# A graph layer on one core: nine instead of twenty-three key tiles multiplied beside the feature products

## Chip, cores and metric

The kernel runs on one core of one Trainium2 chip. The metric is the device time of one execution in microseconds. Several executions were timed; one more was taken with a profile, and all rows below are from that one.

## The reference, cut to what matters

```python
xn = layernorm(x)                                        # x: 6250 nodes x 256
h = (xn @ W).reshape(-1, 4, 64)                          # "feature products"
e = leaky_relu((h*att_src).sum(-1)[src] + (h*att_dst).sum(-1)[dst])   # 106250 edges, sorted by dst
alpha = softmax of e over the edges of each dst
gnn = sigmoid(segment_sum(alpha * h[src], dst) + bias)
q, k, v = split(xn @ Wqkv)                               # "key products" are the k third
k = softmax(k, axis=nodes)                               # over all nodes, for each of 256 columns
mix = ((q @ (k.T @ v per head)) * sigmoid(gelu(LN(xn) @ Wg1) @ Wg2)) @ Wproj
x = x + gnn + mix
x = x + ffn(layernorm(x)) for the nodes of the upper half by a routing score
```

The softmax of the keys runs over all nodes, so the maximum over all 49 tiles of 128 nodes has to be known before the first exponential of a key.

## The kernel before, in words

The 6250 nodes lie in 49 tiles of 128 (`NT`). A prologue makes, for every tile, the features `h` with their score columns (256 + 8 columns, kept in PSUM by `products`, copied out by VectorE for even tiles in `evacuate` and by ScalarE for odd tiles in `body`, stored to `feat_d` in DRAM by SyncE in pairs of tiles) and the target scores, which ScalarE stores in three parts to `adst_d` in pieces of 24 bytes (`store_targets`, L591). From the 15th pair on, SyncE also issues one clearing store to `parts_d` per pair (`clear`, L280).

TensorE runs the 49 feature products in order (L646). Behind the products of tiles 3, 5, 7, ... it also multiplies one key tile (L657), as long as the key tile's number is below `EARLY`: `key_beside(i)` gives key tile (i - 3) / 2 for odd i. ScalarE moves that key tile to `big` with its scale (L580), and VectorE takes it into the running maximum `rmax` (L469).

The remaining key tiles, `EARLY` to 48, come after the prologue, in a stage of their own: `key_products` on TensorE (L1994, two PSUM banks, so that tile i waits until tile i - 2 has been moved), `key_tile` on ScalarE (L1670, in a loop of two tiles a turn) and `maximum_of` on VectorE (L1113, in such a loop too). VectorE's loop stands behind `one_hots(0, 0)` (L1201), which waits for the lists read back from DRAM.

The key stage meets the first step of the edge loop at one place, written by hand into `key_products`:

```python
for i in range(EARLY, NT):
    if i == EARLY + 12:
        scores(0, 0)
    if i >= 2:
        pe.wait_ge(S("keys_kept"), i - 1)
```

`scores(0, 0)` (L1804) waits for rows of `adst_d` (L991) that SyncE can ask for only when all three stores of target scores have landed.

GpSimd waits until all feature stores have landed (L375), then gathers rows of `feat_d` by indirect DMA, one instruction for 128 edges (L693): 16 for step 0, then, once `scores(0, 0)` is done, four for step 1 and two more; then it waits for `turn_scores` of step 0 (L1820). The edge loop has 52 steps; step 0 begins on VectorE with `target_scores(0)` (L1237), which in the program stands behind all of `maximum_of`. Later steps carry the rest of the model (the key exponentials from step 0 on, the merge, the mixer and the feed-forward layer, each some steps behind), and an ending selects the nodes by bisection and writes the result.

Of the kernel before, what the change touches and what calls it, by code (L numbers as in the profile page):

```python
# [45 lines left out]
def sweep(eng, lo, hi, peel, rest, body, n=2):  # L46


    i = lo
    while i < hi and (i < lo + peel or i % n):  # L50
        body(i, i % n)
        i += 1
    times = max(hi - rest - i, 0) // n
    if times < 2:
        times = 0
    else:
        with eng.Fori(i // n, i // n + times) as some:
            for u in range(n):
                body(some * n + u, u)
    for i in range(i + n * times, hi):  # L60
        body(i, i % n)
# [12 lines left out]
def gps_layer(nc, x, xt, src, dst, srct, curt, nxtt, curn, nxtn, curp, basep, ends, first, W, att, Wqkv, Wproj, Wg1, Wg2,  # L74
# [16 lines left out]
    RUNS = GE * 2 // P  # L91
    LP = NI * IE // (RUNS * P)
    CLEARED = 8
    EARLY = 23
    PRO_ROOTS = 4

    with ExitStack() as ctx:
# [143 lines left out]
        prod_bank = lambda i: bank[(2, 3, 6, 7)[i % 4]]  # L241
        key_beside = lambda i: (i - 3) // 2 if i >= 3 and i % 2 and (i - 3) // 2 < EARLY else None
        feature_weights = [(wa_s[:, :, 0:C], W), (sa, att.to_broadcast([P, 2 * C]).rearrange("p (u c) -> p u c", u=2))]
# [623 lines left out]
        def steps(eng, parts_of_body):  # L867

            loop_from = LAG_OUT + 2 + (LAG_OUT % 2)

            def body(k, u):
                for lo, hi, f in parts_of_body:
                    if lo <= (k if isinstance(k, int) else loop_from) < hi:
                        f(k - lo, (u - lo) % 2)
            for k in range(loop_from):
                body(k, k % 2)
            loop_to = NI - 2 - NI % 2
            with eng.Fori(loop_from // 2, loop_to // 2) as half:  # L880
                for u in range(2):
                    body(half * 2 + u, u)
            for k in range(loop_to, NI):
                body(k, k % 2)
# [45 lines left out]
        with nc.Block() as block:  # L930
# [170 lines left out]
            def _(dve):  # L1101
# [95 lines left out]
                def one_hots(k, u):  # L1197
                    dve.wait_ge(S("dlb_in"), 32 * k + 32)
                    if not known_below(k, 1):
                        dve.wait_ge(S("scores_done"), k)  # L1200
                    V.tensor_scalar(hotT, dlb, iota_win[:, 0:1], None, ALU.is_equal  # L1201
                                    ).then_inc(S("hotT_made"), 1)
# [347 lines left out]
                one_hots(0, 0)  # L1550
                sweep(dve, EARLY, NT, 1, 0, maximum_of)
                steps(dve, [EDGES(target_scores), EDGES(edge_hots), EDGES(scores), OUT(outputs), FOLD(fold_totals), MERGE(scale_hidden),
# [8 lines left out]
            def _(act):  # L1561
# [123 lines left out]

                sweep(act, EARLY, NT, 1, 0, key_tile)
                steps(act, [EDGES(exps), MERGE(merge_exp), HALF(hidden), MERGE(gate_hidden), LOAD_MIXER(load_mixer), MAXIMUM(logarithms), CONTEXT(context), SUM(root_table), EDGES(keep_sums),
# [5 lines left out]
            def _(pe):  # L1693
# [101 lines left out]
                def scores(k, u):  # L1795

                    pe.wait_ge(S("hotT_made"), k + 1)
                    pe.wait_ge(S(f"stat_in{u}"), 32 * (k - u) + 64)
                    if not known_below(k, 1):
                        pe.wait_ge(S("maxcol_made"), k)  # L1800
                    for n in range(NB):
                        for j in range(TG):
                            q = j * GI + 2 * n
                            mm = T.matmul(bk_e[:, q * SPLIT:(q + 2) * SPLIT], hotT[:, (n * TG + j) * P:(n * TG + j + 1) * P],  # L1804
                                          stat[:, u, n, :], start=True, stop=True)
                    mm.then_inc(S("scores_done"), 1)
# [180 lines left out]
                def key_products():  # L1987
# [5 lines that stand above are left out]
                        for t in range(CT):  # L1993
                            mm = T.matmul(bank[5 + i % 2][:, 0:C], xnT[:, i, t * P:(t + 1) * P], wk_s[:, t, :],  # L1994
                                          start=(t == 0), stop=(t == CT - 1))
                        mm.then_inc(S("keys_done"), 1)
# [92 lines left out]
```

## Time and profile before

| what | us |
|---|---|
| median of 3 runs | 1617.0 |
| the three runs | 1606.4, 1617.0, 1617.68 |
| the profiled execution: its time | 1609.76 |
| its span, first to last instruction | 1607.9 |
| mean granted clock of TensorE, share of full speed | 0.815 |

Times in the rows are in microseconds from the start of the span unless marked ns. The prologue ends near 91 us, the key stage at 144 us, and the edge loop with its ending takes the other 1460 us.

### The profile page before, as it was taken

To read this page: it belongs to the slowest core of one execution; us is meant where nothing else is said; L and a number is where in the kernel's file an instruction comes from. 1 tells how busy PE (TensorE), PEld (TensorE's weight loads), DVE (VectorE), ACT (ScalarE), POOL (GpSimd) and SP (SyncE) were. 2 spreads that over 40 slices of the span, in tenths; PEclk is the share of its full clock that TensorE was granted. 3 is DMA by queue.
4 is the path that set the end of the run, shared out by engine and by line. 5 is a ranking of instruction groups with operands and counts; after the bars stand their busy time and mean duration, and the time that the engine had idled before them with its cause. 6 is when DMAs were issued, how large, how long until landed. Compare 5 with 4: busy or idle time off the path is not lost.

```text
span 1607.9 us, 24126 instructions
## 1 busy us (share of the span) xinstructions
PE 1133.8 (71%) x5823; PEld 857.2 (53%) x5823; DVE 1011.9 (63%) x2596; ACT 561.5 (35%) x1193; POOL 809.7 (50%) x876
## 2 busy tenths in 40 slices
PE   5964766657687667776776776677777766777886
PEld 4853545435465445554554554555555555555665
DVE  5823564666666567665756565666567666766778
ACT  2532321224343333342433233433433343434431
POOL 1244655565665555556555655565556556555300
PEclk9986889658888778878877887788778777977879
DMA  9883555555544444444544444445445544554314
GB/s 371 218 193 117 162 158 152 131 146 133 137 127 130 127 124 120 130 122 120 127 131 111 123 126 126 126 122 133 121 119 132 136 114 124 133 134 114 83 28 160
DMA packets 155498, 218.64 MB, mean 136 GB/s; under 512 B 46681, under 2 KB 117517, under 8 KB 155453
## 3 DMA queue, kind: packets, MB, share of 16 engines
q0 software_dynamic: 39984, 110.94, 27.5%
q1 hardware_dynamic: 106080, 96.41, 21.3%
q10 hardware_dynamic: 9389, 10.78, 2.2%
q8 instruction: 18, 0.29, 0.1%
q14 instruction: 27, 0.22, 0.0%
HBM read 174.14 MB, written 43.88 MB: 136 GB/s over the span
## 4 chain that ended last, share of the span: by engine, by line
issue 29%; PE 15%; SPq 15%; another core or an unknown queue 13%; DVE 12%; ACT 9%; DMA 5%; DVEq 0%; ACTq 0%
SPq L1017 4%; PE bank L1869 4%; PE bank L646 3%; SPq L991 2%; DVE ring L1297 2%; PE bank L1700 2%; DMA parts<-parts_d 2%; ACT L1608 2%; PE bank L1906 1%; ACT L1591 1%; DVE bank L1265 1%; DMA parts_d<-wout 1%; ACT L1637 1%; ACT hT L1637 1%
## 5 line engine op out<-in xcount | busy, mean ns | idle before, releaser
L693 POOL DMA_INDIRECT ring<-feat_d,idx x832 | 793.6, 954 | 631.0 <-issue 231.9
L1869 PE MATMUL bank<-ring,hot 128*64 128x265 f32 x1664 | 264.0, 462 | 156.6 <-DVE ring L1297 117.8
L1869 PEld LDWEIGHTS bank<-ring,hot 128*64 128x64 f32 x1664 | 162.5, 164 | 240.3 <-issue 120.9
L1906 PE MATMUL bank<-late,w_s 128*128 128x256 f32 x768 | 247.5, 487 | 0.4 <-ACT hT L1637 0.4
L1297 DVE TENSOR_TENSOR ring<-ring,bank 128x1024 f32<-128x1024 f32 x208 | 239.9, 1216 | 2.7 <-issue 1.7
L1906 PEld LDWEIGHTS bank<-late,w_s 128*128 128x128 f32 x768 | 196.6, 260 | 41.9 <-ACT hT L1637 0.5
L1841 PE MATMUL bank<-w_s,hT 128*128 128x256 f32 x720 | 170.0, 391 | 1.2 <-ACT hT L1665 1.2
L1578 ACT ACTIVATE bank<-diff 128x64 f32<-128x64 f32 x52 | 11.8, 228 | 404.3 <-DVE diff L1281 283.5
L1841 PEld LDWEIGHTS bank<-w_s,hT 128*128 128x128 f32 x720 | 137.2, 195 | 20.2 <-ACT hT L1665 1.4
L1820 PE MATMUL bank<-ident,lk 128*16 128x128 f32 x208 | 41.4, 337 | 124.1 <-issue 86.0
L1637 ACT ACTIVATE hT<-bank,cols 128x256 f32<-128x256 f32 x192 | 76.0, 474 | 150.4 <-remote 111.7
L1265 DVE TENSOR_TENSOR_SCAN bank<-brk,bank 16x512 f32<-16x512 f32 x52 | 63.2, 1216 | 85.9 <-remote 64.8
L1277 DVE TENSOR_TENSOR ring<-bank,lastT 128x64 f32<-128x64 f32 x52 | 11.7, 225 | 159.3 <-remote 125.7
L1829 PE MATMUL bank<-ident,srow 16*128 16x16 f32 x208 | 33.1, 272 | 102.6 <-DVE srow L1268 58.5
L1829 PEld LDWEIGHTS bank<-ident,srow 16*128 16x128 f32 x208 | 28.7, 208 | 126.5 <-issue 126.5
L1882 PE MATMUL bank<-wproj_s,sc 128*128 128x256 f32 x196 | 89.4, 603 | 5.8 <-DVE sc L1185 3.1
L1820 PEld LDWEIGHTS bank<-ident,lk 128*16 128x16 f32 x208 | 17.5, 101 | 139.0 <-issue 94.3
L1618 ACT ACTIVATE sc<-bank,cols 128x128 f32<-128x128 f32 x98 | 30.6, 363 | 119.4 <-remote 82.1
L1212 DVE TENSOR_TENSOR hot<-bank,dlocT 128x512 f32<-128x512 f32 x104 | 66.4, 679 | 0.0
L1268 DVE TENSOR_TENSOR_SCAN srow<-brk,bank 16x512 f32<-16x512 f32 x52 | 62.8, 1207 | 1.8
L1608 ACT ACT_TABLE_LOAD x48 | 61.6, 1283 | 0.9
L1618 ACT ACT_TABLE_LOAD x47 | 60.3, 1283 | 0.8
(284 smaller groups left out, 1696.8 us busy)
## 6 DMA issues: line engine op xcount, KB each, us to landing
parts_d<-zero SPq DMA_DIRECT2D x59, 265.0 KB
parts_d<-wout SPq DMA_DIRECT2D x208, 66.2 KB
lists<-dloc_d SPq DMA_DIRECT2D x104, 128.0 KB
ring<-feat_d,idx POOLq DMA_INDIRECT x832
parts<-parts_d SPq DMA_DIRECT2D x49, 265.0 KB
three<-in_x SPq DMA_DIRECT2D x49, 128.0 KB
out<-xnT SPq DMA_DIRECT2D x5, 896.0 KB, 4.2
xnT<-in_xt ACTq DMA_DIRECT2D x4, 896.0 KB
```

The costliest lines, as they stand in the source:

```text
L693: pool.indirect_dma_start(out=ring[:, u * TI + q, 0:AW], out_offset=None, in_=feat_d, in_offset=bass.IndirectOffsetOnAxis(ap=idx[:, u, q:q ...
L1017: sp.dma_start(part_d[c][bass.ds(first[g], WIN), :], wout[c * WIN:(c + 1) * WIN, n, :]).then_inc(S(f"window_out{g % 2}"), 16)
L1212: V.tensor_tensor(hot[:, tiles, :], iota_ps.unsqueeze(1).to_broadcast([P, 2 * TG, WIN]), dlocT[:, bass.ds(k, 1), tiles].rearrange("p a q - ...
L1265: V.tensor_tensor_scan(bk_t[0:TI, :], brk[:, 0:GE], bk_t[0:TI, :], LOWEST, ALU.add, ALU.max).then_inc(S("forth_made"), 1)
L1297: V.tensor_tensor(feats, feats, ex[:, g * TG:(g + 1) * TG, :].unsqueeze(3) .to_broadcast([P, TG, HEADS, HD]), ALU.mult).then_inc(S("scaled ...
L1608: A.activation(hidT[:, u, :], rrow[:, u, :], ACT.Gelu, bias=b1col[:, 0:1]).then_inc(S("hidT_made"), 1)
L1618: a = A.activation(sc[:, u, t * P:(t + 1) * P], mixed[:, C + t * P:C + (t + 1) * P], ACT.Tanh, bias=hbg2[:, t:t + 1], scale=0.5)
L1637: A.activation(hT[:, 4 * u + m, :], bank[6 + m // 2][:, m % 2 * 2 * P:(m % 2 + 1) * 2 * P], ACT.Gelu_apprx_tanh, bias=b1_s[:, 4 * u + m:4 ...
L1841: mm = T.matmul(to, hT[:, m, lo:lo + P], w2_s[:, m, :], start=(m == 0), stop=(m == FT - 1))
L1869: mm = T.matmul(bank[2 + n][c * WIN:(c + 1) * WIN, 0:SW], hot[:, q, :], ring[:, u * TI + q, 0:SW], start=(j == 0), stop=(j == TG - 1))
L1882: mm = T.matmul(bk_t[:, 0:C], sc[:, u, t * P:(t + 1) * P], wproj_s[:, t, :], start=(t == 0), stop=(t == CT - 1))
L1906: mm = T.matmul(bank[6 + g][:, m % 2 * 2 * P:(m % 2 + 1) * 2 * P], w1_s[:, t, m * P:(m + 1) * P], xn2T[:, t, :], start=(t == 0), stop=(t = ...
```

## The change

One constant: `EARLY` is 9 and not 23.

```diff
     CLEARED = 8
-    EARLY = 23
+    EARLY = 9
     PRO_ROOTS = 4
```

Through `key_beside`, key tiles 9 to 22 are no longer multiplied, moved and compared beside feature tiles 21, 23, ..., 47. `key_products`, `key_tile` and `maximum_of` start at tile 9 and so take 40 tiles where they took 26. The place of `scores(0, 0)` moves with it: it stands ahead of key tile 21, where it stood ahead of tile 35; twelve key tiles are ahead of it as before, and 28 behind it, where there were 14.

## Rows read from the trace of the kernel before

**Rows 1.** The prologue and key stage in stretches: busy time (instructions), clock, DMA.

```profile
core 0: us, PE busy (x) PEld busy (x) DVE busy (x) ACT busy (x) POOL busy (x), PEclk, DMA share, GB/s
22.50:50.70 28.20, 28.20 (x118) 23.90 (x118) 25.09 (x96) 12.69 (x41) 9.28 (x20) 1.00 1.04 376
50.70:70.00 19.30, 19.30 (x90) 16.66 (x89) 17.68 (x55) 9.27 (x27) 0.00 (x0) 1.00 0.60 180
70.00:101.70 31.70, 28.64 (x128) 22.85 (x126) 12.34 (x40) 17.60 (x43) 4.69 (x10) 1.00 1.06 173
...
106.40:132.40 26.00, 8.62 (x28) 5.78 (x28) 2.98 (x7) 1.71 (x4) 17.66 (x19) 0.57 0.65 192
132.40:144.50 12.10, 10.48 (x36) 7.63 (x36) 4.63 (x12) 6.19 (x11) 0.00 (x0) 0.82 0.00 0
```

**Rows 2.** Chain that ended last, in order of time: start, length, what.

```profile
49.85 0.86 PE bank L657 x4
50.72 1.78 PE bank L646 x8
...
91.21 10.62 DMA adst_d<-adst_p
```

**Rows 3.** VectorE's maxima beside the features, as one stretch.

```profile
core 0: us, DVE busy (x), PEclk, DMA share, GB/s
22.00:90.00 68.00, 9.62 (x23) 1.00 0.94 272
```

**Rows 4.** DMA traffic from 70 to 101.7 us: queues and issues (KB, us to landing).

```profile
q1 hardware_dynamic: 4500, 4.53, 76.1%
q10 hardware_dynamic: 6612, 0.76, 27.7%
...
feat_d<-ring SPq DMA_DIRECT2D x1, 130.0 KB, 10.7
```

**Rows 5.** GpSimd in order of time: first and last of 22 gathers in a row.

```profile
101.67 1.03 POOL L693 DMA_INDIRECT ring<-feat_d,idx  x1 [19.07 <-issue]
...
128.60 0.94 POOL L693 DMA_INDIRECT ring<-feat_d,idx  x1 [0.30 <-issue]
```

**Rows 6.** TensorE in order of time, from the key stage to the keys' maximum.

```profile
106.39 0.37 PE L1804 MATMUL bank<-stat,lists 128*128 128x24 bf16 x8 [2.61 <-DMA stat<-adst_d]
106.60 4.27 PE L1994 MATMUL bank<-hT,xnT 128*128 128x256 f32 x12
...
133.00 10.48 PE L1994 MATMUL bank<-hT,xnT 128*128 128x256 f32 x36 [7.73 <-ACT big L1670]
...
159.44 0.42 PE L2002 MATMUL bank<-ident,rmax 128*128 128x128 f32 x2
```

**Rows 7.** ScalarE in order of time: key tiles 25, 34 to 38, 41 and 48.

```profile
95.42 0.56 ACT L1670 ACTIVATE big<-bank,padneg,roots 128x256 f32 x1 [0.92 <-PE bank L1994]
...
103.95 0.56 ACT L1670 ACTIVATE big<-bank,padneg,roots 128x256 f32 x1 [0.30 <-PE bank L1994]
108.92 0.56 ACT L1670 ACTIVATE big<-bank,padneg,roots 128x256 f32 x1 [4.40 <-PE bank L1994]
114.64 0.56 ACT L1670 ACTIVATE big<-bank,padneg,roots 128x256 f32 x1 [5.15 <-remote]
122.59 0.56 ACT L1670 ACTIVATE big<-bank,padneg,roots 128x256 f32 x1 [7.39 <-remote]
132.39 0.56 ACT L1670 ACTIVATE big<-bank,padneg,roots 128x256 f32 x1 [9.24 <-remote]
...
136.95 0.56 ACT L1670 ACTIVATE big<-bank,padneg,roots 128x256 f32 x1 [1.14 <-PE bank L1994]
...
143.53 0.56 ACT L1670 ACTIVATE big<-bank,padneg,roots 128x256 f32<-128x256 f32 x1 [0.25 <-PE bank L1994]
```

**Rows 8.** SyncE in order of time: the same four loads for steps 0 and 1.

```profile
102.06 2.48 SPq L991 DMA_DIRECT2D stat<-adst_d  x4
...
110.16 7.18 SPq L991 DMA_DIRECT2D stat<-adst_d  x4
```

**Rows 9.** VectorE in order of time: last maximum, step 0's start, the keys' maximum.

```profile
144.12 0.42 DVE L1113 TENSOR_TENSOR rmax<-rmax,big 128x256 f32<-128x256 f32 x1 [0.28 <-ACT big L1670]
144.47 0.35 DVE L1237 TENSOR_REDUCE lk<-bank 128x64 f32<-128x192 f32 x1
...
161.94 0.42 DVE L1118 TENSOR_REDUCE mg<-bank 128x2 f32<-128x256 f32 x1 [5.67 <-remote]
```

## The prediction

> **What bounds the kernel now.** I read the busy time in stretches first, because the change touches only the first 145 us of the span. From 22.5 to 70 us TensorE is busy all the time at its full granted clock, and VectorE is not far behind: 17.68 of 19.3 us in the second stretch [rows 1]. So the feature stage is TensorE's, with little room on VectorE. From 70 to 101.7 us TensorE still works, but the mean DMA share is 1.06: every DMA engine has something in hand all the time. The chain of waits says the same: up to the last feature tile it is made of feature products (1.78 us for two tiles) and key products (0.86 us for one), and then it goes through 10.62 us in which the last store of target scores is on its way to DRAM [rows 2]. The last feature store also lands only 10.7 us after its issue [rows 4]. The gathers start behind that, at 101.67 us [rows 5].
>
> Then comes the part in which most of the change will be decided. ScalarE's key tiles follow each other at 0.95 us as long as no rows are gathered: tile 25 at 95.42, tile 34 at 103.95, (103.95 - 95.42) / 9. While rows are gathered they come 5.7, 8.0 and 9.8 us apart (35 to 38), and after the last gather, from tile 41 on, at 0.94 us again, (143.53 - 136.95) / 7 [rows 7]. The gathers run from 101.67 to 129.54 without a pause [rows 5], and neither TensorE (8.62 of 26 us), VectorE (2.98) nor ScalarE (1.71) is busy in that stretch, nor are the DMA engines (0.65) [rows 1]. What is late there is the passing on of a finished step: SyncE needs 7.18 us for four loads that took it 2.48 us before [rows 8], and later, again beside gathers, VectorE starts on the keys' maximum 2.1 us after TensorE's end at 159.86 [rows 6, 9]. Step 0 begins on VectorE at 144.47, right behind the last maximum [rows 9]. The rows of step 0 have long been there. So the kernel waits for the 49th key tile, and that one waits for the gathers to be over.
>
> **The change part by part.** The sum is made against the profiled execution: 1609.8 us, of which 1607.9 is the span.
>
> Taken out of the feature stage: 14 key tiles at 0.86 us [rows 2], 12.0 us of TensorE time that all lies on the path, since TensorE is busy throughout. It isn't all got back. Up to feature tile 19 and key tile 8, at 50.7 us, nothing changes. In the next 19.3 us there are 7 key tiles; without them TensorE needs 19.3 - 7 x 0.86 = 13.3 us, and VectorE 17.68 - 7 x 0.42 = 14.7 us, with 9.62 / 23 = 0.42 us for each maximum [rows 1, 3]. VectorE is then the later one by 1.4 us. The features end 12.0 - 1.4 = 10.6 us sooner. ScalarE loses 14 moves and gains room; SyncE's queue holds the same stores and clears, each asked for sooner.
>
> Between the features and the gathers: the stores have to land, and that is DMA work that the change doesn't reduce. From 50.7 to 101.7 us it is 0.60 x 19.3 + 1.06 x 31.7 = 45.2 us of all engines [rows 1]. Even at a share of 1.06 from the first moment it takes 45.2 / 1.06 = 42.6 us where it now takes 51.0, which is 8.4 us sooner. For the first ten of the tiles, until the clears begin, there are only features to store; their share rises with the pace, at most from 0.60 to 0.60 x 1.32 / 0.89 = 0.89 (a tile takes 1.78 / 2 = 0.89 us alone, and 0.89 + 0.86 / 2 = 1.32 us with every second one's key tile), and over 9 us that loses (1.06 - 0.89) x 9 / 1.06 = 1.4 us of it. That leaves 7; I take 6, because the target scores' many small pieces (most of the second queue's 6612 packets for 0.76 MB) take 27.7% of the engines beside the stores [rows 4] and now meet them in a shorter time. The bounds are 0 (the full queues of 70 to 101.7 us empty when they do now) and 10.6 (the stores follow the features). So the gathers start near 95.7.
>
> By a rule of the Trainium skill the queues of SyncE, ScalarE and GpSimd buy no capacity from one another (DMA: Bandwidth & Descriptors, section Issuing engines are not separate DMA queues: all of them end on the same 16 DMA engines and interleave). The rows agree: two queues at 76.1 and 27.7% make the full share [rows 4]. Without that rule the gathers would start 10.6 us sooner, and the sum below would be +2.6 us.
>
> Twelve key tiles ahead of `scores(0, 0)`, now 9 to 20: these cost nothing. The twelfth ended at 103.95 + 0.56 = 104.5 [rows 7], so with the features 10.6 us sooner it ends near 93.9. `scores(0, 0)` came 106.39 - 101.67 = 4.7 us after the first gather [rows 5, 6], hence near 100.4. The cover is the landing of the target scores, with 6.5 us to spare; with a quicker landing that time would be on the path. In those 6.5 us TensorE and ScalarE stand still with 28 key tiles left, because the score products are in front of tile 21 in TensorE's order. ScalarE's tiles and VectorE's maxima are queued behind that wait.
>
> Key tiles beside the gathers: the stretch is set by the 22 gathers, and GpSimd then waits for step 0, so it can't grow with the number of key tiles. I take from before that four tiles get through (35 to 38 then, 21 to 24 now [rows 7]). Then 24 tiles are left where 10 were. Their price is 0.94 us each: 14 x 0.94 = **+13.2 us**, all on the path, as VectorE's maximum (0.42 us) and TensorE's product (0.86 us) are shorter than that.
>
> Sum: -6 for the earlier gathers, +13.2 for 14 more tiles behind them: **+7.2 us**, between +2.6 and +13.2. The 10.6 us that the features save are not added: they are spent in DMA queues and in the wait for `scores(0, 0)`. Step 0 moves from 144.5 to 151.7, and I count this through to the end, for GpSimd is parked until step 0's scores are turned, and all later loads hang on the same chain. The profiled execution would take 1617.0. The timed runs of before lie between 1606.4 and 1617.7 with a mean of 1613.7, so I put the change's runs at 1613.7 + 7.2 = **1621 us**.
>
> **The rivals.** *Key tiles flow beside the gathers.* No line of the code ties a key tile to a gather, and the engines are idle then [rows 1]. If the slow hand-over needs something that doesn't come again, the 28 tiles take 28 x 0.94 = 26.3 us from 100.4 on, and step 0 begins near 128 instead of 144.5: -16.5 us, 1597. Against it: the same lateness shows at another place beside gathers [rows 6, 8, 9]. I give it 0.11, and 0.14 to a half-way case in which 6 to 16 tiles get through instead of four, which is 2 to 12 tiles less in the tail and so +5 to -4 us, further down to -9 if the gathers also start at their earliest: 1605 to 1619.
>
> *TensorE's clock stays low, which makes it slower by more than the forecast.* The granted clock was 0.57 in the stretch of the gathers and 0.82 after it, a mix of the 1.2 and the 2.4 GHz level [rows 1]. The first tiles after it, 39 to 41, came (136.95 - 132.39) / 3 = 1.52 us apart, 0.58 more than the later ones [rows 7]. If the clock didn't rise in the tail, its 24 tiles would cost 24 x 0.58 = 14 us more: +21, 1635. It decides from the point at which TensorE, waiting for ScalarE in every tile, no longer works closely enough for the higher level. Against it: it was busy 10.48 of 12.1 us in that stretch and the tiles did get quicker [rows 1]; I give it 0.07. The Trainium skill's rule on this (TensorE: Matmul & The Clock Gate, Part 1) is that the lower rate is the default and activity lifts it; the rows agree with it as far as they go.
>
> *The features are not the point: nothing starts earlier.* With the DMA queues emptying when they do now the sum is +13.2, 1627. That is the end of the forecast's own range.
>
> **How the numbers follow.** Forecast 0.68, half-way 0.14, flowing 0.11, low clock 0.07. A measurement of this kernel can hardly tell less than 1% from no change: its three runs alone differ by 11 us. One per cent is 16 us, so all of the forecast and the half-way case lie within it, except for the spread of the runs; flowing is just at the border, and I count two thirds of it as faster; the low clock is slower. That is 0.08 faster, 0.83 within 1%, 0.09 slower. The range runs from 1604, below the half-way case, to 1633: the upper bound 1627 and half the spread of the runs; beyond it lie most of the flowing and the low-clock case.
>
> **What would show it.** Right: the chain's last key product beside the features is of key tile 8 near 50.7 us; the last feature product ends near 78 us; DMA share near 1 from about 60 us to the first gather at 94 to 98 us; a standstill of TensorE between key tiles 20 and 21; three to five key tiles until the last gather; then a row of 23 to 25 tiles at 0.94 us and step 0 near 152. Wrong: more than six key tiles between the first and the last gather, which makes it faster; gathers that start at 91 or at 101 us, which moves the sum by 5 us either way; a tail at 1.5 us a tile, which makes it slower; or a later step that gives time back, such as a wait for something that wasn't moved.

## The result, and the profile after

The changed kernel took 1624.35 us (median; 1615.18 to 1637.78), the kernel before 1611.63 beside it: a ratio of 1.0087, 95% interval 1.0068 to 1.0107. The medians are 12.7 us apart; the ratio gives 14 us, because it is taken of the fast runs alone and so leaves out some long runs of the kernel before. The profiled span went from 1607.9 to 1621.6 us, 13.7 longer. So the change costs 13 to 14 us, where +7.2 us was forecast: it came out at the upper bound of +13.2.

Busy time in stretches of the changed kernel (columns as in [rows 1]):

```profile
core 0: us, PE busy (x) PEld busy (x) DVE busy (x) ACT busy (x) POOL busy (x), PEclk, DMA share, GB/s
22.50:50.70 28.20, 28.20 (x117) 23.88 (x117) 24.97 (x96) 12.71 (x42) 9.33 (x20) 1.00 1.04 378
50.70:70.00 19.30, 16.67 (x75) 13.26 (x74) 17.90 (x53) 7.45 (x27) 0.00 (x0) 1.00 0.73 205
70.00:90.00 20.00, 14.87 (x61) 11.98 (x60) 6.68 (x26) 8.09 (x23) 4.78 (x9) 0.89 1.19 175
90.00:101.70 11.70, 9.25 (x35) 6.64 (x33) 1.50 (x4) 5.14 (x10) 0.95 (x1) 0.90 0.80 123
101.70:130.00 28.30, 9.31 (x27) 6.11 (x28) 5.27 (x13) 1.69 (x3) 19.86 (x21) 0.52 0.63 180
130.00:160.00 30.00, 24.74 (x95) 17.25 (x93) 12.60 (x32) 13.98 (x25) 0.00 (x0) 0.89 0.03 9
```

The first stretch is as before. In the second TensorE is no longer always busy, VectorE nearly is. From 70 us on the DMA engines are as full as ever, with less for TensorE to do. The last two lines are the old picture of gathers and tail [rows 1], the tail longer: 25 moves on ScalarE after 130 us.

Its chain of waits, in order of time:

```profile
49.79 0.86 PE bank L657 x4
...
69.22 10.91 PE bank L646 x48
...
82.21 17.63 DMA adst_d<-adst_p
...
102.08 1.66 DMA stat<-adst_d
...
104.02 0.37 PE bank L1804 x8
...
133.09 23.86 PE bank L1994 x92
```

The last feature product ends at 80.1 us, where it ended at 89.0 in the kernel before:

```profile
88.15 0.90 PE bank L646 x4
```

But the last store of target scores, issued at 82.2, is under way for 17.63 us, where it took 10.62 [rows 2]: it lands 2.0 us sooner than before and not 9. GpSimd, ScalarE and VectorE show the rest (first and 22nd gather; key tiles 20 to 25, a later one, and 48; start of step 0):

```profile
100.65 0.95 POOL L693 DMA_INDIRECT ring<-feat_d,idx  x1 [22.88 <-issue]
...
126.91 0.94 POOL L693 DMA_INDIRECT ring<-feat_d,idx  x1 [0.30 <-issue]
```

```profile
99.42 0.56 ACT L1670 ACTIVATE big<-bank,padneg,roots 128x256 f32 x1 [0.30 <-PE bank L1994]
108.18 0.56 ACT L1670 ACTIVATE big<-bank,padneg,roots 128x256 f32 x1 [8.19 <-PE bank L1994]
117.51 0.56 ACT L1670 ACTIVATE big<-bank,padneg,roots 128x256 f32 x1 [8.77 <-remote]
128.20 0.56 ACT L1670 ACTIVATE big<-bank,padneg,roots 128x256 f32 x1 [10.13 <-issue]
132.47 1.02 ACT L1670 ACTIVATE big<-bank,padneg,roots 128x256 f32 x2 [3.70 <-PE bank L1994]
...
137.92 0.56 ACT L1670 ACTIVATE big<-bank,padneg,roots 128x256 f32 x1 [0.31 <-PE bank L1994]
...
156.97 0.56 ACT L1670 ACTIVATE big<-bank,padneg,roots 128x256 f32<-128x256 f32 x1 [0.18 <-PE bank L1994]
```

```profile
157.91 0.35 DVE L1237 TENSOR_REDUCE lk<-bank 128x64 f32<-128x192 f32 x1
```

The gathers start 1.0 us sooner than before [rows 5]. Tiles 21 to 24 come 9.3, 10.7 and 4.3 us apart, where tiles 35 to 38 came 5.7, 8.0 and 9.8 us apart. The fourth of each, 24 here and 38 before, comes a few us behind the last gather, at 132.47 and at 132.39 [rows 7], and from there the tiles run on: this row is called the tail here. From its first tile to the last it is 24.5 us instead of 11.1, so step 0 starts 13.4 us later than before [rows 9]. Step 1 starts 13.5 us later, here first in the kernel before and then in the changed one:

```profile
167.17 0.35 DVE L1237 TENSOR_REDUCE lk<-bank 128x64 f32<-128x192 f32 x1
```

```profile
180.65 0.35 DVE L1237 TENSOR_REDUCE lk<-bank 128x64 f32<-128x192 f32 x1
```

Nothing of it is given back, and it is about what the whole kernel lost.

### The profile page after: what moved, and what is told of

It is laid out like the page before. It is cut to its first block, busy times and chain, and to the rows that moved or that the text cites. A ratio compares the mean times of both kernels' runs of the same rounds, so it can differ in the third digit from the quotient of the medians.

```text
span 1621.6 us, 24210 instructions
## 1 busy us (share of the span) xinstructions
PE 1132.7 (70%) x5823; PEld 855.9 (53%) x5823; DVE 1012.3 (62%) x2596; ACT 561.1 (35%) x1193; POOL 810.4 (50%) x876
## 4 chain that ended last, share of the span: by engine, by line
issue 27%; PE 18%; SPq 13%; another core or an unknown queue 13%; DVE 12%; ACT 9%; DMA 7%; DVEq 0%; ACTq 0%
PE bank L1869 6%; SPq L1017 4%; SPq L991 2%; DMA parts<-parts_d 2%; PE bank L646 2%; DMA parts_d<-wout 2%; PE bank L1994 2%; DVE ring L1297 2%; PE bank L1906 2%; PE bank L1700 2%; ACT L1591 2%; ACT L1608 2%; ACT L1637 1%; DVE bank L1265 1%
## 5 line engine op out<-in xcount | busy, mean ns | idle before, releaser
L1869 PE MATMUL bank<-ring,hot 128*64 128x265 f32 x1664 | 258.2, 459 | 150.0 <-DVE ring L1297 115.3
L1277 DVE TENSOR_TENSOR ring<-bank,lastT 128x64 f32<-128x64 f32 x52 | 11.7, 226 | 147.4 <-remote 119.2
L1994 PE MATMUL bank<-hT,xnT 128*128 128x256 f32 x160 | 47.8, 459 | 24.0 <-ACT big L1670 13.2
L1637 ACT ACT_TABLE_LOAD x45 | 57.7, 1283 | 14.7 <-PE bank L1906 14.0
```

The costliest lines, as they stand in the source:

```text
L1637: A.activation(hT[:, 4 * u + m, :], bank[6 + m // 2][:, m % 2 * 2 * P:(m % 2 + 1) * 2 * P], ACT.Gelu_apprx_tanh, bias=b1_s[:, 4 * u + m:4 ...
L1869: mm = T.matmul(bank[2 + n][c * WIN:(c + 1) * WIN, 0:SW], hot[:, q, :], ring[:, u * TI + q, 0:SW], start=(j == 0), stop=(j == TG - 1))
```

## The experiments

All ratios are to the kernel before, timed beside each kernel. "First gather" is GpSimd's first indirect load, "step 0" the start of L1237 on VectorE.

**Half the dose.**

```diff
-    EARLY = 23
+    EARLY = 16
```

> Half of the change: 16 key tiles beside the feature products, 33 after them. Theory (each key tile moved costs 0.96 us in the tail behind the gathers, and the gathers hardly move): gathers start at 100.5 to 102, step 0 begins near 151 (144.5 + 7 x 0.96), and the kernel is 6 to 7 us slower than before, ratio 1.004. Rival (the loss is not by the tile, but from the standstill ahead of the score products, which comes only when the features end early enough): it is within 2 us of before or within 2 us of the change.

Ratio 1.0037 (1.0007 to 1.0067). First gather at 100.82; step 0 on VectorE:

```profile
151.54 0.35 DVE L1237 TENSOR_REDUCE lk<-bank 128x64 f32<-128x192 f32 x1
```

Seven tiles moved cost 7.1 us at step 0 (151.54 - 144.47), fourteen cost 13.4. The price is one of 0.96 to 1.0 us a tile, with no gain from sooner gathers in either: the tail begins at 132.39 with 23 tiles, at 132.55 with 16 and at 132.47 with nine.

**Gathers held until all key tiles are kept.** One line is put in behind the last wait ahead of the gathers, so later lines move by one.

```diff
             pool.wait_ge(S("lists_out"), 32)
+            pool.wait_ge(S("keys_kept"), NT)
```

> The changed kernel with one wait added: GpSimd starts its gathers only when all 49 key tiles have been moved. Theory (the gathers slow the hand-over from engine to engine, and so the key tiles beside them): tiles 21 to 48 come 0.96 us apart from the score products at 104 us on, the last near 131; the gathers start near 132 instead of 100.65, the rows of step 0 are there near 153, and step 0 begins on VectorE at 153 to 155 instead of 157.9, so the kernel isn't slower than the change although its gathers start 31 us later (about -4 us against it). Rival (the tiles after the score products are slowed by something that starts with those: SyncE's loads, the tokens read again, TensorE's low clock): tiles 21 to 24 still come 5 to 10 us apart, and step 0 begins after 175, 17 us or more behind the change.

Ratio 1.0067 (1.0030 to 1.0105). ScalarE's key tiles 20 to 22 and the last, and VectorE at step 0:

```profile
96.35 0.56 ACT L1671 ACTIVATE big<-bank,padneg,roots 128x256 f32 x1 [0.30 <-PE bank L1995]
106.52 0.56 ACT L1671 ACTIVATE big<-bank,padneg,roots 128x256 f32 x1 [9.61 <-PE bank L1995]
108.22 0.56 ACT L1671 ACTIVATE big<-bank,padneg,roots 128x256 f32 x1 [1.14 <-PE bank L1995]
...
133.35 0.56 ACT L1671 ACTIVATE big<-bank,padneg,roots 128x256 f32<-128x256 f32 x1 [0.17 <-PE bank L1995]
```

```profile
134.29 0.35 DVE L1238 TENSOR_REDUCE lk<-bank 128x64 f32<-128x192 f32 x1
...
156.86 0.17 DVE L1249 COPY idx<-srcT 128x16 int32<-128x16 int32 x1 [21.02 <-DMA ring<-feat_d,idx]
```

With the gathers gone, the 28 tiles behind the scores come (133.35 - 106.52) / 27 = 0.99 us apart; in the 26 us from its scores to 130 us the changed kernel gets three of them through. SyncE's loads and the scores come here too, so it is the gathers that make the key tiles slow. And the order hardly matters: held, step 0 has its indices at 156.86 (153 to 155 expected, as the last tile and the first gather, at 135.29, came 2 to 3 us late); overlapped, at 159.37. Side by side the two take about as long as one after the other. The same hold on the kernel before:

> The kernel before, with GpSimd waiting for all 49 key tiles ahead of the first gather. Theory (gathers and key tiles don't go side by side, so in either order they cost their sum): the 26 late key tiles run at 0.95 us each from 91 us to about 117 with no slow part but the standstill at the scores, the gathers start there, and step 0 takes its indices 21.6 us behind the first gather, near 139, instead of 145.9; but the first six gathers of step 1 are 9 us later than they are now, so that step 1 gives most of it back: within 0.5% of the kernel before. Rival (the time beside gathers is worth something, and holding them loses it): step 0's indices at 150 or later and the whole over 0.5% slower.

Ratio 1.0046 (1.0011 to 1.0081). Its first gather is at 119.46 and its indices at 141.12 instead of 145.93, but step 1 starts at 170.10 instead of 167.17: the first gathers of step 1 are late. That is the theory's side, at its edge: the indices 2 us later than expected, and 0.46% where "within 0.5%" was named. The interval reaches past that limit, so the time alone decides nothing; the indices do, 9 us ahead of the rival's 150.

**Target scores stored in one run per partition.** In the two kernels with this edit the rows of the target scores lie in another order than the reference's; the number of bytes is the same.

```diff
-act.dma_start(adst_d[lo * P:hi * P, :].rearrange("(t p) c -> p t c", p=P), adst_p[:, lo:hi, :]
+act.dma_start(adst_d[lo * P:hi * P, :].rearrange("(p t) c -> p (t c)", p=P), adst_p[:, lo:hi, :].rearrange("p t c -> p (t c)")
```

> The changed kernel with the three stores of target scores written in one run per partition (384 pieces in place of 6272 of 24 bytes); the rows land in another order, so the target scores are not the reference's. Theory (the small pieces keep the DMA queues full, and so the feature stores and the target scores land as late as before although the features end 9 us sooner): DMA is through with the stores by 84 to 90 us, and the gathers start at 86 to 91 instead of 100.65; the key tiles then lie beside them sooner, and step 0 begins 6 to 11 us sooner than in the change. Rival (the last stores are late for another reason, such as the clearing stores or the way to DRAM itself): gathers still start at 97 to 101.

> The kernel before with the same edit of the three stores (the target scores land in another order). Theory: the features end at 89 us as before, and the gathers follow them by 3 to 6 us, at 92 to 95 instead of 101.67. Then the change would gain 5 us or more at the gathers' start when the pieces are joined, where it gains 1 us with them. Rival: gathers still start at 99 to 102, and the two kernels with joined pieces start theirs within 2 us of each other.

Ratios 1.0005 (0.9972 to 1.0039) with nine tiles and 0.9929 (0.9898 to 0.9961) with 23. The second queue from 70 to 101.7 us and the first gather, with 23 tiles:

```profile
q10 hardware_dynamic: 543, 0.33, 3.4%
```

```profile
91.47 0.95 POOL L693 DMA_INDIRECT ring<-feat_d,idx  x1 [10.39 <-issue]
```

With nine tiles:

```profile
90.99 0.94 POOL L693 DMA_INDIRECT ring<-feat_d,idx  x1 [13.42 <-issue]
```

Without the 6272 pieces of 24 bytes the second queue's time falls from 27.7% [rows 4] to 3.4%, and the gathers start 10 us sooner in both kernels. The Trainium skill puts the smallest transfer at full rate at 512 bytes (DMA: Bandwidth & Descriptors, section Specifications); the fall has that direction, but no run here shows the limit itself, as two of the three joined stores, with 384 and 168 bytes a piece (48 and 21 KB in 128 pieces each), stay below it. But the two kernels still start their gathers within 0.5 us of each other, though their features end 7.6 us apart (79.9 and 87.5), so the 5 us expected between them did not come; and step 0 is still 151.32 - 136.08 = 15.2 us apart. So the small pieces delay the gathers in either kernel, and they are not what swallowed the change's 8.9 us.

**Clears behind the last feature store.** Nine stores of 265 KB stood between the feature stores, in the same queue.

```diff
-                if 14 <= p < 14 + CLEARED + 1:
-                    clear(NT if p == 14 else p - 15)
+            for t in range(CLEARED + 1):
+                clear(t - 1 if t else NT)
```

> The change, with the nine clears of parts_d issued behind the last feature store instead of one behind each store from pair 14 on. Nothing is left out. Theory (the gathers' start is set by the work in the DMA queues from 70 us on, of which the clears' 1060-byte pieces are nearly half the time of their queue, so the 9 us that the features gained were spent behind the clears): the gathers start 7 to 10 us sooner, 91 to 94 us instead of 100.65, the last gather goes as much sooner, and step 0 starts near 149 to 151 instead of 157.9; the whole is 5 to 9 us shorter than the change, 1.000 to 1.004 of the kernel before. Rival (it is the time of the small target-score pieces themselves that holds the gathers): start within 2 us of 100.65, and no gain; 1.008.

> The kernel before, with the nine clears of parts_d issued behind the last feature store. Nothing is left out. Theory (clears ahead of the stores in the same queue hold the gathers): the first gather starts 2 to 4 us behind the last feature store's issue at 89, at 91 to 93 instead of 101.67, which is only 3 to 5 us later than with nine tiles and the clears last (88.41): of the 9 us between the ends of the features a third to a half comes through once the clears are out of the way. Fewer key tiles are through before the gathers slow them, so the tail grows by some 6 tiles and step 0 starts 4 to 8 us sooner than 144.5, at 136 to 141; the whole 0.995 to 0.998 of the kernel before. Rival (with 23 tiles the features' end and not the clears holds the gathers): start at 98 or later, ratio 0.999 to 1.001.

Ratios 1.0030 (0.9990 to 1.0069) with nine tiles and 0.9957 (0.9925 to 0.9989) with 23. With nine tiles, the first gather, the last feature store (KB, us from issue to landing) and the busy time from 70 to 92 us:

```profile
88.41 0.94 POOL L693 DMA_INDIRECT ring<-feat_d,idx  x1 [11.92 <-issue]
```

```profile
feat_d<-ring SPq DMA_DIRECT2D x1, 130.0 KB, 7.0
```

```profile
70.00:92.00 22.00, 19.01 (x82) 14.65 (x81) 6.46 (x25) 10.79 (x27) 7.61 (x12) 1.00 1.19 184
```

The same three views with 23 tiles:

```profile
94.93 0.95 POOL L693 DMA_INDIRECT ring<-feat_d,idx  x1 [13.60 <-issue]
```

```profile
feat_d<-ring SPq DMA_DIRECT2D x1, 130.0 KB, 5.2
```

```profile
70.00:92.00 22.00, 19.75 (x90) 16.18 (x88) 10.77 (x35) 11.08 (x30) 4.67 (x9) 1.00 0.81 132
```

This is the edit that tells it. The gathers start 12.2 us sooner with nine tiles and 6.7 sooner with 23, so now they do start 94.93 - 88.41 = 6.5 us sooner in the kernel whose features end sooner. The last feature store lands 7.0 us after its issue with nine tiles, where the change needed 13.5:

```profile
feat_d<-ring SPq DMA_DIRECT2D x1, 130.0 KB, 13.5
```

With 23 tiles the DMA share from 70 to 92 us is 0.81: the queues are no longer full, and the features set the start. The starts were off by 2 to 3 us in both kernels, in opposite directions, which makes the difference larger than the 3 to 5 us expected. Step 0 is at 147.20 (149 to 151 expected) and at 137.59 (136 to 141 expected). The reason named for the second, a tail longer by some 6 tiles, did not hold: nine tiles are left (40 to 48), where the tail had eleven (38 to 48).

Both edits on the change:

> The change, with the clears behind the last feature store and the target scores stored in one run per partition, so that their rows land in another order than the reference's. Theory (what held the gathers back was DMA work of two kinds, clears in the feature stores' queue and small pieces beside it): with both out of the way the first gather follows the features, which end at 80, by 3 to 6 us: at 83 to 86, and the forecast's 10.6 us between this kernel and its pair with 23 tiles is nearly there. Rival (the sum of bytes alone holds it): at 88, as with the clears moved alone. Step 0 near 141 to 147, ratio 0.997 to 1.003.

Ratio 0.9973 (0.9937 to 1.0008). The first gather is at 84.72, 15.9 us sooner than in the change and 5.3 us behind the last feature product (79.4); step 0 is at 141.69, 16.2 us sooner. So two kinds of DMA work held the gathers, as expected. Its pair with 23 tiles was not run, so whether the forecast's 10.6 us would show there stays open. Step 0 is still later than with 23 tiles and the clears alone moved.

**Scores behind the last key tile.**

```diff
                     for i in range(EARLY, NT):
-                        if i == EARLY + 12:
-                            scores(0, 0)
                         ...
+                    scores(0, 0)
```

> The change, with scores(0, 0) issued on TensorE behind the last key tile instead of in front of key tile 21. Theory (key tiles run at 0.95 us whenever no gather runs and hardly at all beside gathers; the wait for the scores put tile 21 and all later ones behind the start of the gathers, and the six gathers of step 1 that follow the scores made that stretch longer): no standstill ahead of tile 21, some five tiles more before the slow part, only 16 gathers ahead of the last key tile, hence 18 to 21 tiles in the tail, and step 0 starts near 143 to 147 instead of 157.9, 11 to 15 us sooner. The six gathers of step 1 then fall beside step 0, and give back up to 7 us: the whole is 5 to 14 us shorter than the change, 0.999 to 1.005 of the kernel before. Rival (the tiles are slow for some other reason than gathers, such as a cold start after the wait, or the order doesn't matter): step 0 within 3 us of 157.9.

> The kernel before, with scores(0, 0) issued on TensorE behind the last key tile instead of in front of key tile 35. Theory, as for the same edit on the change: the tail behind the gathers falls from 10 tiles to some 5 to 9, and begins some 7 us sooner since only 16 gathers are ahead of it; step 0 starts near 132 to 138 instead of 144.5, 7 to 12 us sooner. Of that the six gathers of step 1 beside step 0 give back up to 7 us: 0 to 12 us shorter than the kernel before, 0.993 to 1.000. Rival (with 14 tiles fewer in its tail the kernel before is limited by the rows of step 0, not by the key tiles): step 0's scores start sooner but its indices are taken no sooner than 145.

Ratios 1.0043 (1.0004 to 1.0082) and 1.0017 (0.9981 to 1.0054). Starts of steps 0 and 1 on VectorE, with 23 tiles:

```profile
135.76 0.35 DVE L1237 TENSOR_REDUCE lk<-bank 128x64 f32<-128x192 f32 x1
...
163.94 0.34 DVE L1237 TENSOR_REDUCE lk<-bank 128x64 f32<-128x192 f32 x1
```

Step 0 moves by 8.7 us, as expected (in the change by 16.7, to 141.17, 2 us more than expected), but step 1 keeps only 3.2 of it, since its first six gathers now wait for the later scores, at 135.76 instead of beside the key tiles. In the change it keeps 12.0 (168.62 instead of 180.65). In both, step 1 follows step 0 by 28 us instead of 22.7: the late gathers give back some 5 us of whatever step 0 gains. In the kernel before, where 0.993 to 1.000 was expected, no gain is left that the timing shows.

**Towards a faster kernel.** Clears and scores both moved:

> Both moves on the kernel before: the clears behind the last feature store and scores(0, 0) behind the last key tile. Theory: the first gather at 91 to 93 and step 0 near 130 to 134; step 1 then follows at 28 us, as in the run with the scores alone moved, because its first six gathers now wait for those scores: near 160 where it was 167.2. The whole 0.994 to 0.998 of the kernel before. Rival: the six gathers cost as much as the sooner step 0 gives, step 1 at 165 to 168, ratio 0.998 to 1.001.

Ratio 0.9985 (0.9952 to 1.0018). Step 0 at 132.72, step 1 at 160.38, as the theory had it, but the ratio was to be 0.998 at most, and step 1 starts no sooner than with the clears alone (160.37). Then the clears alone, with the scores no longer waiting for them:

```diff
-adst_d[NT * P:ROWS, :] ... .then_inc(S("zeros_out"), 16)
+adst_d[NT * P:ROWS, :] ... .then_inc(S("row_zeroed"), 16)
 ...                                   # prefetch_rows, step 0
-                        sp.wait_ge(S("zeros_out"), 16 * (CLEARED + 2))
+                        sp.wait_ge(S("row_zeroed"), 16)
 ...                                   # windows, first store
+                            sp.wait_ge(S("zeros_out"), 16 * (CLEARED + 1))
```

> The kernel before, with the nine clears behind the last feature store, and with the zeroing of the padded target rows counted on a semaphore of its own, so that the loads of step 0's target scores wait for that one row block and no longer for the clears; the first window store waits for the clears instead. Nothing is left out. Theory (with the clears alone moved, the scores of step 0 came at 119.1 because their loads waited for the clears, and the first six gathers of step 1 waited 5.5 us for those scores): first gather near 95 as there, the scores at 103 to 112, no pause in front of the 17th gather, the last gather 5 us sooner and so the tail of key tiles too; step 0 at 131 to 135 instead of 137.6, the whole 0.990 to 0.995 of the kernel before. Rival (the loads of the scores are slow beside the gathers whatever they wait for): the scores at 116 or later and no gain over the clears alone, 0.995 to 0.998.

Ratio 0.9954 (0.9919 to 0.9988). The scores on TensorE, with the clears alone moved:

```profile
119.09 0.36 PE L1804 MATMUL bank<-stat,lists 128*128 128x24 bf16 x8 [16.50 <-DMA stat<-adst_d]
```

With their own semaphore, scores (L1807, three lines further down) and 17th gather:

```profile
112.59 0.37 PE L1807 MATMUL bank<-stat,lists 128*128 128x24 bf16 x8 [9.35 <-issue]
```

```profile
119.26 1.06 POOL L693 DMA_INDIRECT ring<-feat_d,idx  x1 [4.05 <-remote]
```

The scores come 6.5 us sooner, but the 17th gather starts 6.7 us behind them, and the four loads that feed them took SyncE 7.23 us beside the gathers. Step 0 is at 135.66, 1.9 us sooner than with the clears alone, and the time is the same. The scores lie between what the theory (103 to 112) and the rival (116 or later) expected; in time and in the slow loads the rival is right. Both are a little faster than the kernel before, and the second misses the 0.990 to 0.995 expected of it.

## Why the prediction was right or wrong

**The bound and the tail: right.** The chain's last key product beside the features is that of tile 8, ending at 50.65. Fourteen more tiles in the tail were to cost 13.2 us; the tail grew by 24.5 - 11.1 = 13.4 us. Half the dose cost half, and the time went through to the end undiminished.

**Tiles beside the gathers: four, as taken.** The forecast counted tile 38, at 132.39, among the four that get through, although the last gather ended at 129.54. Counted alike, tiles 21 to 24 got through and 24 were left, where 10 were. Up to the end of the last gather itself it was three tiles before (35 to 37) and two in the change (21 and 22; tile 23 came 0.35 us behind it). The reason given, that hand-overs are slow while rows are gathered, is now shown by holding the gathers, for a long row of gathers; how far it reaches is said at the end. "Key tiles flow beside the gathers" and the half-way case fall with it.

**TensorE's clock: right.** Granted 0.52 of full speed beside the gathers, 0.89 in the tail, and the tail's later tiles came (156.97 - 137.92) / 20 = 0.95 us apart.

**The cover of the twelve tiles ahead of the scores: right, with less to spare.** Tile 20 was kept at 99.98 and the scores came at 104.02, so 4.0 us and not 6.5; TensorE stood still for 4.8 us there, as expected between tiles 20 and 21.

**The features' end: 8.9 us sooner, not 10.6.** VectorE was to need 14.7 us in the stretch from 50.7 to 70 us, and was busy for 17.90 of 19.3. Freed of maxima it takes up work that stood behind them in its order, such as these two in that stretch of the changed kernel (busy time and mean in ns behind the bar):

```profile
L531 DVE TENSOR_TENSOR dlocT<-w_s 128x832 bf16<-128x832 f32 x1 | 1.0, 1016 | 0.0
...
L535 DVE TENSOR_TENSOR lastT<-w_s 128x832 bf16<-128x832 f32 x1 | 1.0, 1014 | 0.0
```

**The gathers' earlier start: the term that was mis-sized.** "That leaves 7; I take 6" measured 1.0 us, next to the bound of 0 whose reason was given as "the full queues of 70 to 101.7 us empty when they do now"; a start at 101 us was one of its own signs of being wrong. (The two runs that move the scores alone leave all that is ahead of the gathers as it is, and start them at 97.33 and 99.70: a start is good to some 2 to 3 us, and the gain is 1 to 2.4.) Nothing of it reached the tail, which begins at 132.4 to 132.5 in both kernels, so the sum came out as in the rival in which nothing starts earlier, +13.2. Why not even 1 us came through there stays open.

Two numbers in the working of the 7 were off. By 70 us the stores were to have used 0.89 x 9 + 1.06 x 10.3 = 18.9 us of all DMA engines; they used 0.73 x 19.3 = 14.1, because the features came at VectorE's pace and clears wait for their pairs. That is 4.8 us of engine time left over for later. And the work itself, taken as 45.2 us of engine time, came to 14.1 + 1.19 x 20 + 0.80 x 11.7 = 47.3 by 101.7 us, for the same 9 MB. Together that is (4.8 + 2.1) / 1.06 = 6.5 us off the 7, by this reckoning. The forecast let the clears shift as freely as the stores; but from 70 us on seven clears, 7 x 265 KB = 1.86 MB of the queue's 4.47, stand ahead of the last stores. With them out of the way the pair of kernels does show 6.5 us. The small pieces, for which the forecast took off 1 us, cost 10 us in either kernel, but not more in the changed one.

The rule drawn on there, that queues buy no capacity from one another (the Trainium skill, DMA: Bandwidth & Descriptors, section Issuing engines are not separate DMA queues), agrees with this: taking work out of either queue brought the gathers forward.

Even with gathers 6 us sooner the sum need not have been -6 + 13.2. With the clears moved, the kernels are 6.5 us apart at the first gather and 9.6 apart at step 0, the other way round: with nine tiles 27 key tiles were left in the tail, with 23 tiles nine, so 18 more and not 14. Twelve tiles went ahead of the scores in both. Behind the scores one tile (21) got through before the tail with nine tiles, where the scores came at 108.02 among the gathers; with 23 tiles it was five (35 to 39), for there the scores came at 119.09, after the first 16 gathers had ended.

**The time: partly luck.** The forecast of 1621 us is 3 us short of the measured 1624.35, but the change's own cost was forecast some 6 us too low. The start of the sum, the mean of three runs, 1613.7, lay 2 us above the median of 40, 1611.63, and hid a part of the missing cost.

## What to carry to other kernels

Before counting a sooner producer as a sooner consumer, look at what lies between them: where the DMA share is already 1, what else is queued decides when a store lands (13.5 us here, 7.0 with the clears behind it), and work with a far deadline (the clears) belongs behind work with a near one. Two stages that don't share a busy engine may still not overlap; how much of one got through beside the other in the trace is the number to use. Work moved from a stage where it was covered to one behind that overlap cost its full price here, 0.96 us a tile.

## What the runs showed of the hardware

While GpSimd issues a long row of indirect loads back to back, what other engines hand to one another comes late, though none of them is busy (TensorE 9.31, VectorE 5.27 and ScalarE 1.69 of the 28.3 us from 101.7 on). The DMA engines are not the reason by their load: their share is near 1 from 106 to 114 us in the changed kernel and about 0.5 from 114 to 128, and the tiles come late in both. SyncE's four small loads for steps 0 and 1 in the changed kernel show it, as in [rows 8]:

```profile
100.06 2.48 SPq L991 DMA_DIRECT2D stat<-adst_d  x4
...
111.61 11.38 SPq L991 DMA_DIRECT2D stat<-adst_d  x4
```

Key tiles come 9 to 11 us apart there instead of 0.95, and 0.99 with the gathers moved away. But a gather alone does not do it. In [rows 7] tiles 32 to 34 still come 0.95 us apart behind the first gather, at 101.67, and in the other runs whose tiles fall there they keep their pace for 3 to 6 us. The late tiles last until 2 to 5 us behind the last gather of the row. In the kernel before with the joined target scores, the six gathers of step 1 stand by themselves, 10 us behind the others. Eight key tiles pass beside them at 0.95 us each, (128.65 - 122.03) / 7 (first and last of the six gathers, and of these tiles):

```profile
121.68 1.15 POOL L693 DMA_INDIRECT ring<-feat_d,idx  x1 [10.31 <-PE bank L1804]
...
128.31 0.94 POOL L693 DMA_INDIRECT ring<-feat_d,idx  x1 [0.30 <-issue]
```

```profile
122.03 0.56 ACT L1670 ACTIVATE big<-bank,padneg,roots 128x256 f32 x1 [0.59 <-PE bank L1994]
...
128.65 0.56 ACT L1670 ACTIVATE big<-bank,padneg,roots 128x256 f32 x1 [0.30 <-issue]
```

What in the chip does this stays open; shown is only that it comes and goes with a long row of gathers, some us behind its start and its end.
